# Attention steps of a transformer block: scores and values issued in alternating pairs of matmuls

**Trace summary.** One profiled execution on the slowest core, in us unless ns is written; L12 is line 12 of the kernel. 1 busy time (PEld: TensorE's weight loads), 2 busy tenths in 40 slices (PEclk: granted clock), 3 DMA queues, 4 the chain that ended last, 5 costly groups with the idle time before them and its releaser, 6 DMA issues.

```text
span 352.0 us, 5994 instructions
## 1 busy us (share of the span) xinstructions
PE 294.3 (84%) x1874; PEld 173.6 (49%) x1890; DVE 223.6 (64%) x668; ACT 192.8 (55%) x287; POOL 163.8 (47%) x200
## 2 busy tenths in 40 slices
PE   3698899979999999999999896679999998999100
PEld 1354443335433454333332342359999987878000
DVE  7889449974898768663633179616777755566064
ACT  1264669956689977889779401024444443443050
POOL 7113225451445314632314024677777777777231
PEclk9999999987999999999999999579999999999655
DMA  4400000110010101010110010011111111121461
GB/s 106 138 1 0 23 22 0 41 43 0 22 50 28 56 20 52 22 41 20 45 48 22 0 32 1 0 45 54 54 52 51 57 47 54 55 49 57 119 203 60
DMA packets 15862, 15.72 MB, mean 45 GB/s; under 512 B 3640, under 2 KB 13176, under 8 KB 15832
## 3 DMA queue, kind: packets, MB, share of 16 engines
q1 hardware_dynamic: 11624, 9.15, 8.6%
q0 software_dynamic: 2816, 6.17, 6.0%
q10 hardware_dynamic: 1392, 0.02, 0.2%
HBM read 10.67 MB, written 4.65 MB: 44 GB/s over the span
## 4 chain that ended last, share of the span: by engine, by line
PE 53%; DVE 16%; POOL 11%; issue 8%; ACT 6%; DMA 4%; SPq 0%; DVEq 0%; ACTq 0%; POOLq 0%
PE AV L1288 14%; PE S L1275 9%; POOL yrows L591 4%; POOL xg L579 4%; ACT tanh L678 4%; PE R L1223 3%; POOL gvz L571 3%; PE R L1237 2%; PE R L1258 2%; PE S L1405 2%; PE R L1438 2%; PE AV L1422 2%; DMA xg<-h2rows,gidx 2%; DVE room L1189 2%; PE R L1422 2%
## 5 line engine op out<-in xcount | busy, mean ns | idle before, releaser
L678 ACT ACTIVATE tanh<-S 128x1024 f32<-128x1024 f32 x128 | 123.9, 1024 | 26.8 <-PE S L1275 26.0
L1288 PE MATMUL AV<-tanh,gvz 128*32 128x512 f32 x512 | 69.8, 614 | 0.0
L1275 PE MATMUL S<-QA,KA 32*128 32x512 f32 x256 | 49.3, 495 | 5.6 <-ACT tanh L678 2.5
L579 POOL DMA_INDIRECT xg<-h2rows,gidx x39 | 37.5, 961 | 15.1 <-issue 10.7
L591 POOL DMA_INDIRECT yrows<-yv,sidx x39 | 38.6, 990 | 12.5 <-issue 10.1
L707 ACT ACTIVATE tanh<-S 128x344 f32<-128x344 f32 x39 | 17.8, 457 | 48.1 <-PE S L1410 48.1
L456 POOL TENSOR_TENSOR rstd<-ve,mhalf 128x4 f32<-128x4 f32 x12 | 12.6, 1051 | 48.4 <-DVE ve L781 48.3
L1275 PEld LDWEIGHTS S<-QA,KA 32*128 32x128 f32 x256 | 20.7, 183 | 23.6 <-issue 10.7
L1172 DVE TENSOR_TENSOR tanh<-tanh,S 128x344 f32<-128x344 f32 x39 | 19.9, 510 | 16.5 <-ACT tanh L707 16.5
L1181 DVE TENSOR_REDUCE yv<-R 128x128 f32<-128x256 f32 x39 | 16.3, 418 | 15.6 <-DMA yrows<-yv,sidx 14.7
L1312 PE MATMUL AV<-warm 128*128 128x512 bf16 x102 | 25.2, 395 | 0.4 <-issue 0.2
(11 more groups left out here) (200 smaller groups left out, 639.7 us busy)
## 6 DMA issues: line engine op xcount, KB each, us to landing
wraw<-in_L_ffn_Wg SPq DMA_DIRECT2D x8, 172.0 KB
wraw<-in_L_ffn_Wu SPq DMA_DIRECT2D x8, 172.0 KB
xin<-in_L_attn_x SPq DMA_DIRECT2D x4, 256.0 KB, 3.4
h2rows<-h POOLq DMA_DIRECT2D x4, 256.0 KB, 2.8
wraw<-in_L_ffn_Wd SPq DMA_DIRECT2D x8, 128.0 KB
room<-yrows SPq DMA_DIRECT2D x4, 256.0 KB, 4.5
gvz<-yrows SPq DMA_DIRECT2D x4, 256.0 KB, 5.5
out_x<-xin SPq DMA_DIRECT2D x4, 256.0 KB, 2.1
```

The costliest lines, as they stand in the source:

```text
L579: pool.indirect_dma_start(xg[:, j % XRING], None, h2rows, bass.IndirectOffsetOnAxis(ap=gidx[:, j:j + 1], axis=0)).then_inc(gathered[j % XR ...
L678: a.activation(tanh[:, n % 4], S[:, pr], ACT.Tanh, bias=-THRESHOLD * SHARPNESS, scale=SHARPNESS).then_inc(tanh_ready, 1)
L1275: last = mm(S[:, pr, u], KA[r0:r0 + 32, i, kt * P:(kt + 1) * P], QA[r0:r0 + 32, i, :], start=True, stop=True)
L1288: last = mm(AV[32 * lane:32 * lane + 32, :], gvz[:, kt, i, lane], tanh[:, n % 4, lane % 2], start=s == 0, stop=s == STEPS - 1)
```

**Old kernel.**

| | us |
|---|---|
| runs | 356.04, 355.71, 351.74 |
| median | 355.71 |
| profiled execution, its own time | 353.73 |
| its span | 352.0 |

**Computes.**

```python
def _L0_attn_ref(x, w_q, w_k, w_v, g_q, g_k, w_o, b_o, gamma, beta):
    B, T, D = x.shape                       # 4, 512, 128
    x_norm = _layernorm(x, gamma, beta)
    ...                                     # q, k from x_norm, v from x, 16 heads of 8
    q = _l2_normalize(q)
    k = _l2_normalize(k)
    align = jnp.einsum('bhqd,bhkd->bhqk', q, k)
    resonance = 0.5 + 0.5 * jnp.tanh((align - COLLAPSE_THRESHOLD) * SHARPNESS)
    ...                                     # gate_q, gate_k: sigmoid gates for each head and token
    modulation = resonance * gate_q[..., :, None] * gate_k[..., None, :]
    fused = jnp.einsum('bhqk,bhkd->bhqd', modulation, v)
    fused = fused.transpose(0, 2, 1, 3).reshape(B, T, HEADS * HEAD_DIM)
    return fused @ w_o + b_o
```

**Modification.**

`scores` and `values` take a third argument, the half `pr` of the step, and do two lanes in a call. The loop calls them in turn: scores of the first half of step s, values of the first half of step s - 1, scores of the second half, values of the second half. Each pair of value matmuls waits for the tanh of its half; `av_done` is still signalled once a step, behind the second pair. The last step's values are two calls behind the loop.

```diff
@@ -1259,35 +1259,35 @@
                     mm(r[:], spread[rows, 2 * a + 1], qkT_lo[rows, a], start=False, stop=True
                        ).then_inc(ring_full, 1)
 
-            def scores(b, s):
+            def scores(b, s, pr):
                 i, kt = s // TT, s % TT
-                if kt == 0:
+                if kt == 0 and pr == 0:
                     pe.wait_ge(*freed("q", b, i))
                     pe.wait_ge(*freed("k", b, i))
-                for pr in range(2):
-                    n = 2 * (STEPS * b + s) + pr
-                    if n >= 2:
-                        pe.wait_ge(tanh_ready, n - 1)
-                    if pr == 0 and (s in HEAT_STEPS or b == s == 0):
-                        heat(S[:, 0, 0], 1)
-                    for u in range(2):
-                        r0 = 32 * (2 * pr + u)
-                        last = mm(S[:, pr, u], KA[r0:r0 + 32, i, kt * P:(kt + 1) * P], QA[r0:r0 + 32, i, :],
-                                  start=True, stop=True)
-                    last.then_inc(scores_ready, 1)
-
-            def values(b, s):
+                n = 2 * (STEPS * b + s) + pr
+                if n >= 2:
+                    pe.wait_ge(tanh_ready, n - 1)
+                if pr == 0 and (s in HEAT_STEPS or b == s == 0):
+                    heat(S[:, 0, 0], 1)
+                for u in range(2):
+                    r0 = 32 * (2 * pr + u)
+                    last = mm(S[:, pr, u], KA[r0:r0 + 32, i, kt * P:(kt + 1) * P], QA[r0:r0 + 32, i, :],
+                              start=True, stop=True)
+                last.then_inc(scores_ready, 1)
+
+            def values(b, s, pr):
                 i, kt = s // TT, s % TT
-                if s == 0 and b >= 1:
+                if s == 0 and b >= 1 and pr == 0:
                     pe.wait_ge(fused_ready, b)
-                if kt == 0:
+                if kt == 0 and pr == 0:
                     pe.wait_ge(gvz_ready, QUADS * b + i + 1)
-                for lane in range(LANES):
-                    n = 2 * (STEPS * b + s) + lane // 2
-                    pe.wait_ge(tanh_ready, n + 1)
+                n = 2 * (STEPS * b + s) + pr
+                pe.wait_ge(tanh_ready, n + 1)
+                for lane in (2 * pr, 2 * pr + 1):
                     last = mm(AV[32 * lane:32 * lane + 32, :], gvz[:, kt, i, lane], tanh[:, n % 4, lane % 2],
                               start=s == 0, stop=s == STEPS - 1)
-                last.then_inc(av_done, 1)
+                if pr == 1:
+                    last.then_inc(av_done, 1)
 
             def post(b, part):
                 if part == 0:
@@ -1335,13 +1335,15 @@
             for b in range(B):
                 more = b + 1 < B
                 for s in range(STEPS):
-                    scores(b, s)
+                    before_b, before_s = (b, s - 1) if s > 0 else (b - 1, STEPS - 1)
+                    scores(b, s, 0)
+                    if before_b >= 0:
+                        values(before_b, before_s, 0)
+                    scores(b, s, 1)
                     if b == s == 0:
                         heat(AV[:], HEAT_START[3])
-                    if s > 0:
-                        values(b, s - 1)
-                    elif b > 0:
-                        values(b - 1, STEPS - 1)
+                    if before_b >= 0:
+                        values(before_b, before_s, 1)
                     if s == 0 and more:
                         prep_x(b + 1)
                     if s == 2 and b >= 1:
@@ -1361,7 +1363,8 @@
                         turn_qk(b + 1)
                     if more and s in OPERAND_STEPS:
                         prep_operand(b + 1, OPERAND_STEPS.index(s))
-            values(B - 1, STEPS - 1)
+            values(B - 1, STEPS - 1, 0)
+            values(B - 1, STEPS - 1, 1)
             for part in range(3):
                 post(B - 1, part)
                 heat(AV[:], HEAT_COUNTS[part])
```

**Predicted.** TensorE and ScalarE nearly share the attention loop's bound; after the change TensorE alone sets the pace. A step of 3.2 us, 0.65 us more, costs 41 us over 64 steps: 355.7 + 40 = about 395 us, range 374 to 408.

**Outcome.** Change in run time: +19.1%.

| | median us | runs | ratio to before, 95% interval |
|---|---|---|---|
| before | 354.99 | 351.74 to 356.04 | |
| changed | 422.2 | 420.53 to 424.11 | 1.1913 [1.1818, 1.2009] |

The change costs 67.2 us. The direction was forecast, the size was not: 395 us with an upper end of 408 us. The profiled execution has a span of 420.2 us, against 352.0 us.

The account below looks back on a forecast made before the run.

Parts of the forecast that it names:

- two value lanes take as long as four: Attention loop, values: the loop's last pair, running alone, takes 1.06 us, as long as a quad of four value matmuls.
- pairs with scores between them can't overlap, and TensorE alone sets the pace: Attention loop: two value pairs split by scores run apart; TensorE needs 1.34 us a half step against a tanh's 1.02 us.
- The rival, pairs that overlap with the scores between them: Attention loop: half a step fits into 1.02 us, ScalarE's idle time halves, about 344 us; faster by over 2% had chance 0.03.
- four scores with nothing to wait for take 0.6 us: Attention loop, scores before the change: four that wait for nothing take 0.6 us; a pair holds TensorE 0.44 us before values.
- The sum for the new step: Attention loop: 2.7 us for scores and values plus about 0.5 us other work, 3.2 us a step, 0.65 us more.
- half a step becomes 0.44 + 0.9 = 1.34 us: Changed attention loop, TensorE: a pair of scores 0.44 us plus a pair of values 0.9 us per half step.
- about 0.5 us for projections, transposes and warming matmuls: Attention loop, TensorE's other work per step: what is left of 2.38 us busy after values 1.0 and scores 0.85 us.

**Why the prediction had the direction and missed the size.**

The main cause of the 67.2 us: in the kernel before, the four value matmuls of a step ran side by side in four column groups (0.99 us from their start to the next matmul), and the four score matmuls in four row groups where none had to wait (0.44 us, from 51.16 to 51.60 us in the timeline). The change issues them two at a time with the other kind between, and a pair takes as long as all four: 0.43 and 0.98 us. A step holds TensorE for 2.83 us where it held it for 1.43 us when nothing had to wait. Over 64 steps that is 90 us, of which some 24 us fell into time that the loop had lost already, mostly to waits, as its length went from 166.7 to 232.9 us. Most of it was between the two pairs of scores: from their start to the next matmul the scores of the kernel before held TensorE for 43.4 us, which is 16 us more than 64 times 0.43 us.

What the runs leave open is how the 90 us divide. An estimate from a few rows puts some 0.3 us of the 1.41 us of a half step down to going from one kind of matmul to the other and back, and not to the matmuls themselves. That would be about 19 of the 90 us. No run tried such changes alone.

Point by point:

- That two value lanes take as long as four, which the prediction read from the last pair of the loop, which ran alone: right. With two of the four value matmuls left out in 60 of 64 steps, and the order of before, the kernel took 354.74 us, ratio 1.0003 [0.9965, 1.004]. With two matmuls of zeros put beside each pair of the changed kernel it took 423.28 us against 422.2 us.
- That pairs with scores between them can't overlap, and TensorE alone sets the pace: right. With only the values taken apart, by an 8-column matmul between the pairs, and scores whole and ahead of them, the kernel took 398.13 us. So neither the alternation as such nor waits for tanh are needed for most of the loss. In the changed kernel TensorE was busy for 232.4 of the 232.9 us of the loop.
- The rival, pairs that overlap with the scores between them, for 344 us: it fell. In the changed kernel scores start 0.98 to 0.99 us behind the start of the values, just as a lone pair of values takes.
- The reading that four scores with nothing to wait for take 0.6 us: wrong, they take 0.44 us. In the row that it came from, at 187.78 us, the second pair starts 0.19 us behind the first, at 187.97 us, just after the tanh that frees its half of S ended (187.92 us). The sum for the new step doesn't use this 0.6 us; it charges 0.44 us to each half, and that held.
- The term "half a step becomes 0.44 + 0.9 = 1.34 us": too small, 0.43 + 0.98 = 1.41 us. The 0.99 us from the start of four values to the next matmul stood in the rows. 0.9 us is near what values take when more values follow (0.88 us, once, at the end of the loop), and in the changed loop scores or other work follow, after 0.98 us. Over 128 half steps it is worth 9 us.
- The term "about 0.5 us for projections, transposes and warming matmuls": this is the step that failed, by 0.3 us a step or 19 us. The changed loop took 232.9 us, 3.6 us a step, and less 2.83 us that leaves 0.8 us. The change added no such work. Added up over the trace from each start to the next, it held TensorE for 0.84 us a step in the changed loop and for 0.86 us in the loop before (with 0.32 us for each of 12 warming matmuls whose records are missing), so the term was too small for the kernel before already. It was what was left of 2.38 us busy in a step after 1.0 us for values and 0.85 us for scores "with the pauses between them", and two of these three were off. The scores with their pauses took 0.68 us a step (43.4 us over 64 steps), 0.17 us less. And the 2.38 us came from a busy share of 94%, which takes idle time off, though the 0.85 us was to hold the pauses already, and which counts missing matmuls as idle. In the trace of the kernel before, 37 warming matmuls that write S have a weight load, and only 25 of them have a record of the matmul (the two rows below). Without the 36 warming matmuls in the loop the changed kernel took 411.3 us, 10.9 us less, so such work now counts one for one.

```profile
L1312 PE MATMUL S<-warm 128*128 128x512 bf16 x25 | 9.6, 383 | 1.2 <-DVE KA L912 0.9
L1312 PEld LDWEIGHTS S<-warm 128*128 128x128 bf16 x37 | 4.1, 110 | 18.6 <-ACT tanh L678 9.9 <-issue 7.5 <-ACT QA L647 1.3
```

- Together the two terms are 28 us, close to the 27 us between the forecast of 395 us and the 422.2 us measured. That they agree so well is partly luck, as smaller errors cancel: the step of the kernel before, taken as 2.53 us from 50 to 197 us, was 2.60 us over the whole loop, which takes back some 5 us, and roundings down in the sum and 1 to 2 us outside the loop give about as much again. The upper end, 408 us, left no room for the two terms.

The Trainium skill, TensorE: Matmul & The Clock Gate, section "Part 3: Packing small matmuls — row/col tiling", says that small matmuls addressed to different row or column groups run concurrently, with a measured speedup of 3.07 for four row tiles. The traces here agree that they run side by side: the added matmuls of zeros started 0.01 to 0.02 us behind the real ones and cost nothing. Against a pair, four matmuls do here twice the work in the same time.

**What to carry to other kernels.**

Matmuls that share the array by row or column groups are one unit of time: count groups, not matmuls, and measure a group from its start to the next matmul's start, with the same kind of work behind it as it will have. Before a finer interleave, look for a place in the trace where a part of such a group already runs alone. Its time is the price of each part, and here it was as long as that of the whole group. When an engine goes from partly waiting to never waiting, build the new loop from what it does, each group by start to start, and not from its busy share. The busy share here counted the wait of 0.19 us between two pairs of scores as busy, since the record of a score matmul lasts 0.50 us, and it counted 12 warming matmuls as idle, since their records are missing. Compare the number of matmuls with the number of weight loads before you subtract from it.

**What the runs showed of the hardware.**

- A matmul with 8 columns over the whole array, placed between two value pairs, holds TensorE for 0.11 us itself and made the two pairs take 0.99 + 0.98 us instead of 0.99 us together. Most of the price is the lost company, not the matmul.
- The warming matmuls in the changed loop kept no clock up: without them the granted clock over 220 us of the loop was 0.99, the full level of 2.4 GHz for nearly all of it, and TensorE was busy for 219.3 us.
- Leaving out 120 of the 256 value matmuls in the kernel before changed its time by no more than 0.4% either way, by its interval. Twice as many value matmuls in the changed kernel took 423.28 us against 422.2 us. In this layout a half-empty group is free to fill, and costs the same when it isn't.
- Two pairs of values in different column groups start 0.01 us apart when nothing stands between them, at the end of the changed loop: three pairs, the last after a wait, took 2.24 us there.
